# Message stage of a graph network: four units of 12 or 14 tiles a row in place of 13 groups of four

## The diff under test

A row is worked in four units of 14, 12, 14 and 12 tiles instead of 13 groups of four. All transposes of a unit go into one PSUM tile of two banks, and one ScalarE copy takes them out. Each operation of DVE and ScalarE covers a unit. The first two units of a row add up in one accumulator and the last two in another, and each half is read and added to the sums. The lags and the order of the stages are new: PE has gather (lag 1), turn (0), scatter (2); DVE has add (0), rests (1), the sum of a half (3); ScalarE has copy (0), relu (1). Lags count units.

```diff
--- before.py
+++ after.py
@@ -791,20 +791,20 @@
     return row * NB + (NB + b + 1)
-def staged(eng, *stages):
-    def steps(row, before, last=NB):
+def staged(eng, *stages, n=NB):
+    def steps(row, before, last=n):
         for b in range(last):
             for lag, f in stages:
                 if b >= lag:
-                    if last == NB:
+                    if last == n:
                         f(row, b - lag)
                 elif before is not None:
-                    f(before, b - lag + NB)
+                    f(before, b - lag + n)
     steps(0, None)
     with eng.Fori(1, CH) as row:
@@ -1734,128 +1734,162 @@
                 staged(eng, (1, turn), (2, gather), (6, scatter))
+UNITS = ((0, 14), (14, 26), (26, 40), (40, SLOTS))
+NU = len(UNITS)
+LONGEST = max(end - first for first, end in UNITS)
+HALF = UNITS[2][0]
+def by_unit(row, u):
+    return row * NU + (NU + u + 1)
+def tiles_of(u):
+    return range(UNITS[u][0], UNITS[u][1])
+def chunk_at(row, s):
+    return bass.ds(s, 1) if s < CH else bass.ds(row, 1)
+def high_halves(words):
+    return words.bitcast(BF16).rearrange("p (e two) -> p e two", two=2)[:, :, 1]
 def message_first_phase(nc, k):
-    msg_of, msg_back = buffers(6)
-    (three, back3), (two, back2) = buffers(3), buffers(2)
     with Phase(nc, "message") as ph:
-        hot = [ph.sb(f"hot{i}", [P, 2, BT // 2, P, 2], BF16) for i in range(NB)]
-        sel_src = [ph.sb(f"sel_src{i}", [P, BT, P], BF16) for i in range(3)]
-        edge = [ph.sb(f"edge{i}", [P, b - a, D], F32) for i, (a, b) in enumerate(HALVES)]
-        raw = [ph.sb(f"raw{i}", [P, BT, D], F32) for i in range(3)]
-        msg = [ph.sb(f"msg{i}", [P, 3, BT, D], F32) for i in range(6)]
-        psT = [ph.ps(f"psT{i}", [P, BT * P], BF16) for i in range(2)]
-        psG = [ph.ps(f"psG{i}", [P, 512], F32) for i in range(3)]
-        acc = ph.ps("acc", [P, 512], F32)
-        turned, copied = ph.sem("turned"), ph.sem("copied", NB)
+        hot = [ph.sb(f"hot{b}", [P, 2, BT // 2, P, 2], BF16) for b in range(NB)]
+        sel_src = [ph.sb(f"sel_src{i}", [P, LONGEST, P], BF16) for i in range(2)]
+        edge = [ph.sb(f"edge{i}", [P, HALF, D], F32) for i in range(2)]
+        raw = [ph.sb(f"raw{i}", [P, LONGEST * D], F32) for i in range(2)]
+        room = 3 * LONGEST * D
+        msg = [ph.sb(f"msg{u}", [P, room], F32)[:] for u in range(2)] + \
+              [k.wide[:].rearrange("p c d -> p (c d)")[:, n * room:(n + 1) * room] for n in range(2)]
+        thirds = ph.sb("thirds", [P, D], F32)
+        psT = ph.ps("psT", [P, 2 * 1024], BF16)
+        psG = [ph.ps(f"psG{i}", [P, 1024], F32) for i in range(2)]
+        acc = [ph.ps(f"acc{i}", [P, 512], F32) for i in range(2)]
+        turned, copied = ph.sem("turned"), ph.sem("copied", NU)
         hot_in = [ph.sem(f"hot_in{b}") for b in range(NB)]
-        gathered, added, made = ph.sem("gathered", NB), ph.sem("added", NB), ph.sem("made", NB)
-        scattered, row_read = ph.sem("scattered", NB), ph.sem("row_read", 1)
-        rest_made, cut = ph.sem("rest_made"), ph.sem("cut", NB)
-        thirds = ph.sb("thirds", [P, D], F32)
+        gathered, added, made = ph.sem("gathered", NU), ph.sem("added", NU), ph.sem("made", NU)
+        scattered, half_read = ph.sem("scattered", NU), ph.sem("half_read", 4)
+        rest_made, parted = ph.sem("rest_made"), ph.sem("parted", NU)
         here_in = [ph.sem(f"here_in{i}") for i in range(2)]
         ph.begin()
         rows = k.edge_rows.rearrange("(p t) d -> p t d", p=P)
+        def size(u):
+            return UNITS[u][1] - UNITS[u][0]
+        def part(u, m):
+            return msg[u][:, m * LONGEST * D:(m * LONGEST + size(u)) * D]
+        def unit_of_last(b):
+            return max(u for u, (first, end) in enumerate(UNITS) if first < (b + 1) * BT)
         with nc.Block() as block:
             @block.sync
             def _(eng):
                 with eng.Fori(0, CH) as row:
                     for b in range(NB):
-                        for n, (first, end) in enumerate(HALVES):
-                            if b * BT == first:
-                                eng.wait_ge(added, done(row, end // BT - 1 - NB))
-                                eng.dma_start(edge[n][:], rows[:, bass.ds(row * SLOTS + first, end - first), :])\
-                                   .then_inc(here_in[n], 16)
-                        eng.wait_ge(scattered, done(row, b - NB))
+                        for half in range(2):
+                            if b == half * (HALF // BT):
+                                eng.wait_ge(added, by_unit(row, 2 * half + 1 - NU))
+                                eng.dma_start(edge[half][:], rows[:, bass.ds(row * SLOTS + half * HALF, HALF), :])\
+                                   .then_inc(here_in[half], 16)
+                        eng.wait_ge(scattered, by_unit(row, unit_of_last(b) - NU))
                         eng.dma_start(hot[b][:].rearrange("p n q s m -> p (n q s m)"), kept_hots(k.kept_dst, row, b))\
                            .then_inc(hot_in[b], 16)
             @block.vector
             def _(eng):
-                def add(row, b):
-                    eng.wait_ge(gathered, done(row, b))
-                    eng.wait_ge(made, done(row, b - back3[b]))
-                    half = int(b * BT >= HALVES[0][1])
-                    first, last = (HALVES[half][n] for n in (0, 1))
-                    if b * BT == first:
+                def add(row, u):
+                    n, half = size(u), u // 2
+                    at = UNITS[u][0] - half * HALF
+                    eng.wait_ge(gathered, by_unit(row, u))
+                    eng.wait_ge(made, by_unit(row, u - 2))
+                    if u % 2 == 0:
                         eng.wait_ge(here_in[half], row * 16 + 16)
-                    s = b * BT - first
-                    eng.tensor_tensor(flat(raw[three[b]][:]), psG[three[b]][:, 0:BT * D],
-                                      flat(edge[half][:, s:s + BT, :]), ALU.add).then_inc(added, 1)
-                def part_rests(row, b):
-                    m = msg[msg_of[b]]
-                    high = m[:].rearrange("p n t d -> p (n t d)").bitcast(BF16)\
-                        .rearrange("p (n e two) -> p n e two", n=3, two=2)[:, :, :, 1]
-                    eng.wait_ge(made, done(row, b))
-                    eng.tensor_tensor(flat(m[:, 1, :, :]), flat(m[:, 0, :, :]), high[:, 0, :], ALU.subtract)\
+                    eng.tensor_tensor(raw[u % 2][:, 0:n * D], psG[u % 2][:, 0:n * D], flat(edge[half][:, at:at + n, :]),
+                                      ALU.add).then_inc(added, 1)
+                def part_rests(row, u):
+                    eng.wait_ge(made, by_unit(row, u))
+                    eng.tensor_tensor(part(u, 1), part(u, 0), high_halves(part(u, 0)), ALU.subtract)\
                        .then_inc(rest_made, 1)
-                    eng.wait_ge(rest_made, row * NB + (b + 1))
-                    eng.tensor_tensor(high[:, 2, :], flat(m[:, 1, :, :]), high[:, 1, :], ALU.subtract)\
-                       .then_inc(cut, 1)
-                def add_row(row, b):
-                    if b == NB - 1:
-                        eng.wait_ge(scattered, done(row, b))
-                        eng.tensor_reduce(thirds[:], acc[:, 0:3 * D].rearrange("p (n c) -> p c n", n=3),
-                                          AX_X, ALU.add).then_inc(row_read, 1)
-                        eng.wait_ge(row_read, 2 * row + 2)
+                    eng.wait_ge(rest_made, row * NU + (u + 1))
+                    eng.tensor_tensor(high_halves(part(u, 2)), part(u, 1), high_halves(part(u, 1)), ALU.subtract)\
+                       .then_inc(parted, 1)
+                def add_half(row, u):
+                    if u % 2 == 1:
+                        half = u // 2
+                        eng.wait_ge(scattered, by_unit(row, u))
+                        eng.wait_ge(half_read, row * 4 + (2 * half + 4))
+                        eng.tensor_reduce(thirds[:], acc[half][:, 0:3 * D].rearrange("p (n c) -> p c n", n=3),
+                                          AX_X, ALU.add).then_inc(half_read, 1)
+                        eng.wait_ge(half_read, row * 4 + (2 * half + 5))
                         here = flat(k.sums[:, bass.ds(row, 1), 0:D])
-                        eng.tensor_tensor(here, here, thirds[:], ALU.add).then_inc(row_read, 1)
-                staged(eng, (0, add), (1, part_rests), (3, add_row))
+                        eng.tensor_tensor(here, here, thirds[:], ALU.add).then_inc(half_read, 1)
+                staged(eng, (0, add), (1, part_rests), (3, add_half), n=NU)
             @block.scalar
             def _(eng):
-                def copy(row, b):
-                    eng.wait_ge(turned, row * NB + (b + 1))
-                    eng.wait_ge(gathered, done(row, b - back3[b]))
-                    eng.copy(flat(sel_src[three[b]][:]), psT[two[b]][:]).then_inc(copied, 1)
-                def rectify(row, b):
```

(64 more changed lines are left out.)

## What the kernel has to compute

```python
src = edge_index[0]
dst = edge_index[1]
msg = jax.nn.relu(x[src] + edge_attr)
aggr = jax.ops.segment_sum(msg, dst, num_segments=x.shape[0])
h = (1.0 + EPS) * x + aggr
h = jax.nn.relu(h @ W1.T + b1)
h = jax.nn.relu(h @ W2.T + b2)
return h @ W3.T + b3
```

## The kernel as it stood

| what | value |
|---|---|
| median of 3 runs | 6469.55 us |
| range | 6467.05 to 6487.05 us |
| the profiled execution's own time | 6471.33 us |
| its span | 6469.3 us |
| DVE busy | 5422.2 us (84%) |
| PE busy (matmul) | 4315.1 us (67%) |
| ScalarE busy | 2820.2 us (44%) |
| mean granted clock of PE | 0.782 |

### Its profile

One profiled execution on the slowest core, in us unless ns is written; L12 is line 12 of the kernel. 1 busy time (PEld: TensorE's weight loads), 2 busy tenths in 40 slices (PEclk: granted clock), 3 DMA queues, 4 the chain that ended last, 5 costly groups with the idle time before them and its releaser, 6 DMA issues. The chain is left out here.

```text
span 6469.3 us, 252412 instructions
## 1 busy us (share of the span) xinstructions
PE 4315.1 (67%) x77257; PEld 3766.6 (58%) x77552; DVE 5422.2 (84%) x15996; ACT 2820.2 (44%) x10366; POOL 2093.7 (32%) x2033
## 2 busy tenths in 40 slices
PE   3566638996884887266665555556666666488887
PEld 3456537885884665255555444546666666377776
DVE  7999989996558888688888788878888888899887
ACT  0000007775884666165655555541111111277665
POOL 0355520003663666044444444433233323000000
PEclk6677769998997999666666655667777777699999
DMA  7500008995884999199999999987777777488886
GB/s 309 231 0 0 0 8 312 336 336 173 250 251 164 345 346 345 37 312 299 296 301 289 280 283 280 285 253 243 240 239 234 236 240 242 149 312 304 308 295 228
DMA packets 1198213, 1551.17 MB, mean 240 GB/s; under 512 B 372186, under 2 KB 701814, under 8 KB 1191720
## 3 DMA queue, kind: packets, MB, share of 16 engines
q1 hardware_dynamic: 1146408, 1496.07, 69.3%
q0 software_dynamic: 51584, 52.90, 2.5%
HBM read 903.11 MB, written 645.39 MB: 239 GB/s over the span
## 5 line engine op out<-in xcount | busy, mean ns | idle before, releaser
L723 POOL DMA_INDIRECT edge_rows<-p_ranked_rows,p_ranked_index x686 | 715.0, 1042 | 863.0 <-DMA p_ranked_rows<-in_edge_attr 657.3
L931 ACT CAST p_conv_counts<-p_conv_psA 128x512 bf16<-128x512 f32 x1274 | 732.8, 586 | 239.4 <-PE p_conv_psA L952 198.1
L1405 ACT ACTIVATE p_ranked_unused<-p_ranked_psR 128x128 bf16<-128x128 f32 x2548 | 674.1, 287 | 0.0
L964 PE MATMUL p_conv_acc<-table,p_conv_counts 128*128 128x192 bf16 x5096 | 633.6, 246 | 57.2 <-DVE sums L911 57.2
L131 DVE TENSOR_TENSOR p_conv_hot<-iota_twice,by_dst 128x512 bf16<-128x512 bf16 x1862 | 640.7, 415 | 7.9 <-PEq L104 4.5
L723 POOL DMA_INDIRECT edge_rows<-p_attend_rows,p_attend_index x338 | 345.1, 1021 | 788.5 <-DMA p_attend_rows<-in_edge_attr 694.7
L1567 ACT ACTIVATE p_attend_msg<-p_attend_logit 128x16 f32<-128x16 f32 x637 | 135.2, 216 | 1036.8 <-DVE p_attend_logit L1530 686.6
L1429 PE MATMUL p_ranked_psQK<-qm,p_ranked_sel 128*128 (+1 forms) x7644 | 482.0, 188 | 155.7 <-DMA p_ranked_hot<-kept_src 56.8
L952 PE MATMUL p_conv_psA<-p_conv_hot 128*128 128x128 bf16 x5096 | 550.8, 219 | 40.4 <-DMA p_conv_hot<-kept_dst 26.3
L1598 PE MATMUL p_attend_acc<-p_attend_msg,p_attend_hot_src 128*128 128x204 bf16 x2548 | 455.4, 317 | 177.9 <-DVE sums L1557 130.2
L1586 PE MATMUL p_attend_psV<-kv,p_attend_sel 128*128 128x64 bf16 x7644 | 436.9, 218 | 190.3 <-DVE p_attend_msg L1539 189.9
(11 more groups left out here) (290 smaller groups left out, 12474.1 us busy)
## 6 DMA issues: line engine op xcount, KB each, us to landing
kept_dst<-p_conv_hot SPq DMA_DIRECT2D x637, 256.0 KB, 2.3
kept_src<-p_layer_hot SPq DMA_DIRECT2D x637, 256.0 KB
p_ranked_nodes<-slot_rows SPq DMA_DIRECT2D x637, 256.0 KB, 5.6
kept_sel<-p_ranked_sel SPq DMA_DIRECT2D x637, 256.0 KB, 5.2
p_attend_sel<-kept_sel SPq DMA_DIRECT2D x637, 256.0 KB, 3.9
p_message_hot<-kept_dst SPq DMA_DIRECT2D x637, 256.0 KB, 5.5
p_conv_hot<-kept_dst SPq DMA_DIRECT2D x343, 256.0 KB
edge_rows<-sums SPq DMA_DIRECT2D x7, 11648.0 KB, 95.3
```

The lines of the kernel that those rows point to most:

```text
L723: eng.indirect_dma_start(k.edge_rows, bass.IndirectOffsetOnAxis(self.index[b][:, t:t + 1], 0), self.rows[b][:, t, :], None, bounds_check=k ...
L931: eng.copy(flat(counts[counts_of[b]][:]), psA[bank_of[b]][:]).then_inc(copied, 1)
L964: last = eng.matmul(acc[:, 0:3 * width].rearrange("p (a n c) -> p a n c", a=1, n=3), counts[counts_of[b]][:, j, :], table[:, inner, :, 0:w ...
L1405: last = eng.activation(unused[:, three[b], t, :], psR[two[b]][:].rearrange("p (q s m) -> p q s m", s=P, m=2) [:, t // 2, :, t % 2], ACT.R ...
```

## Timing with the edit

The edit cost 8.0% of the run time.

The kernel takes 6992.28 us (6990.1 to 7000.17, 4 runs) against 6472.08 us for the kernel before in the same comparison: ratio 1.080, 95% interval 1.078 to 1.082. The change costs 520 us. (The kernel before was measured again beside the experiments and took 6486 and 6480 us there; a difference between two kernels from different comparisons is good to some 15 us.) The message stage alone went from about 820 us to about 1340 us; the stages ahead of it start it at nearly the same moment of the span.

What follows compares the result with a forecast made beforehand. The prediction took a loop between PE and DVE to bound the message stage: 196 steps of 5.45 us make 1068 us, 250 more than now, 6720 at full clock; 70 us for PE's clock gives 6790 us, range 6700 to 6940.

Steps and rivals of the forecast that it cites:

- The loop: In the message stage, gather u, add u, rests u-1, scatter u-1 and gather u+1 wait in turn; only the turn overlaps DVE.
- Saved DVE work does not help: In the message stage, DVE operations fall from 39 to 12 a row, DVE work to some 13 us, yet the loop lengthens it.
- Length of the loop at full clock: Message-stage step: gather 1.14, DVE 3.0, scatter 1.11, about 0.2 for ends and hand-overs, 5.45 us; 196 steps cost 250 us more.
- The clock: PE rests 2.4 us a step; a half to third of its 2.25 us doubled, step nearer 5.9 us; 70 us taken.
- Copy, relu and transfers under the loop: In the message stage, ScalarE's copy and relu and the transfers fit under the loop, with no time added for them.

## Looking back

### Why the direction was right and the size too small

The change cost 520 us (6992 against 6472 us), and the main cause is the new order of the pipeline. Gather of unit u on PE, its add on DVE, the rests (the cutting into bf16 parts) of unit u-1 on DVE behind it, scatter of u-1 on PE and gather of u+1 form one loop with nothing of PE alongside but the transposes. Exchanging only the two DVE stages, so that the rests come ahead of the add, brought the time to 6660 us. Giving the old groups of four the new lags and order made that kernel 7476 us. With the loop in place the loss splits into about 310 us for the loop at full clock and about 210 us for PE's lower clock inside it: with PE's pause filled by repeated transposes, the clock was full and the mean step fell from 6.83 to 5.76 us (6793 us in all).

**The loop: right.** The forecast named this loop from the order of the stages and the waits, and said that only the transposes would run beside DVE. In the trace after, each of the 196 adds waits for a gather, 685 us in all, and PE stands at least 1.5 us ahead of each scatter until the second rest is done. The kernel before ran its scatters four groups behind the gathers, and DVE was 0.91 busy in the stage; after, it is 0.49 busy.

**Saved DVE work does not help: right.** DVE operations, the row sums apart, went from 39 to 12 a row, and DVE's busy time fell by 94 us, with no gain in time. The forecast took 1.0 ns an element and 160 ns fixed, which is 0.93 and 1.06 us for 768 and 896 elements; the add takes 0.96 and 1.09 us:

```profile
L1820 DVE TENSOR_TENSOR p_message_raw<-p_message_psG,p_message_edge 128x896 f32<-128x896 f32 x98 | 107.0, 1092 | 431.1 <-PE p_message_psG L1876 431.1
L1820 DVE TENSOR_TENSOR p_message_raw<-p_message_psG,p_message_edge 128x768 f32<-128x768 f32 x98 | 93.8, 958 | 253.7 <-PE p_message_psG L1876 253.7
```

**Length of the loop at full clock: 5.45 us forecast, 5.76 measured.** The forecast added gather, three DVE operations, scatter and hand-overs. The run with PE's pause filled by repeated transposes, at full clock, has DVE's three operations at 3.20 us with the hand-over, scatter at 1.15 and gather to the next add at 1.41. The forecast had 3.0, 1.11 and 1.14, and 0.2 for ends and hand-overs, in all 0.3 us less a step. It took the second rest for as long as the others, though its mean in the trace before was already longer, 450 ns against 416 for a group of four:

```profile
L1798 DVE TENSOR_TENSOR p_message_msg<-p_message_msg 128x256 bf16<-128x256 f32 x637 | 286.8, 450 | 21.7
L1795 DVE TENSOR_TENSOR p_message_msg<-p_message_msg 128x256 f32<-128x256 f32 x637 | 265.2, 416 | 23.4 <-ACT p_message_msg L1822 22.9
```

On 896 elements it is 1.20 us against 1.08. Over 196 steps the term is 61 us too small.

**The clock: the step that failed.** The forecast saw that PE would pause in every step and lose clock, and pointed to a stage of the kernel before with PE 0.68 busy and a clock of 0.72. It took it that a third to a half of PE's 2.25 us of gather and scatter a step would double, and put that at 70 us. It is about 210 us. The pieces of PE that set the step, scatter and gather, take 3.63 us in the mean step instead of the 2.56 they take at full clock: 1.07 us more, 210 us over the stage. The run with the pause filled shows it in the whole time, 199 us less. The forecast's premise was near the truth and its arithmetic was not: doubling a third to a half of 2.25 us adds 0.75 to 1.1 us a step, 147 to 220 us over the stage. Worked out so, with nothing else changed, the forecast would have been 6870 to 6940 us.

Windows over one step of the changed kernel with the lower clock (us, busy time of PE, PEld, DVE, ACT and POOL, granted clock, DMA share, GB/s) show where:

```profile
6207.30:6208.20 0.90, 0.53 (x10) 0.35 (x7) 0.90 (x2) 0.00 (x0) 0.00 (x0) 1.00 0.76 291
6208.60:6209.60 1.00, 0.00 (x0) 0.00 (x0) 0.97 (x2) 0.92 (x1) 0.00 (x0) 1.00 0.85 273
6209.60:6210.50 0.90, 0.00 (x0) 0.00 (x0) 0.79 (x1) 0.90 (x2) 0.00 (x0) 0.75 0.85 237
6210.60:6212.70 2.10, 2.10 (x14) 1.96 (x15) 0.00 (x0) 0.47 (x1) 0.00 (x0) 0.50 0.62 254
6212.80:6214.20 1.40, 1.40 (x40) 1.40 (x39) 0.00 (x0) 0.00 (x0) 0.00 (x0) 0.76 0.15 13
```

Transposes and the first part of PE's pause are at full clock, where it gains nothing; late in the pause it falls, the whole scatter behind it runs at 0.50, and it recovers within the gather. Three of four steps are of this kind; in one of the three the clock falls only 0.2 us into the scatter. The granted clock as a mean over a stage weighs pauses like work; the median of the scatter matmul, 362 ns against 247, says more. The Trainium skill, "TensorE: Matmul & The Clock Gate", section "What's actually happening", names an idle and a busy state of this clock, 1.2 and 2.4 GHz. The trace agrees: the scatter matmuls gather at 247 and 362 ns, and the stage's 0.81 is a mean of stretches at 1.00 and at 0.50.

**Copy, relu and transfers under the loop: right for the changed kernel.** The forecast let them cost nothing. PE waited 3.3 us in all for the copies. Loading the one-hots of the two groups of four that two units share in halves, each as soon as its unit is scattered, changed the time by 1 us (6991 us). Transfers come up only once the loop is open: with the rests ahead of the add a clean step takes 4.3 us and the mean one 5.1, since PE waits up to 3.3 us for one-hots. Loading the shared groups in halves there gave back only 27 us (6633 us). In that trace PE waits once in each row, 2.5 us in the mean, for one-hots that are issued behind the 832 KB load of edge features; 49 such waits would be some 125 us of the 153 us by which that kernel is slower than the one before (an estimate; no run moved this load, so the cause is not shown).

The missing 200 us are thus 61 us for the length of the loop and 140 us for the clock.

### What to carry to other kernels

When work is cut into longer pieces and the lags are cut with it, write down for each engine the order of its stages and follow the waits around: if a stage's input is made behind an operation that needs this engine's own last output, the two engines take turns, and the step is the sum of both. A saved instruction then helps only where it stands in that sum; here 27 DVE operations fewer a row came with 520 us more, and the exchange of two stages on one engine was worth 332 us. Where such a loop makes TensorE pause, price scatter and gather behind the pause at the lower clock, piece by piece (here three of four scatters), and not by the stage's mean clock. Then look at the order of the loads in their queue: one that waits for a late buffer holds up those behind it.

### What the runs showed of the hardware

More matmul work made the kernel faster. Some 1.3 us of repeated transposes a step, inside a pause that TensorE had anyway, raised the granted clock from 0.81 to 1.00 and took 199 us off the time.

The clock did not fall evenly, and the length of the pause does not tell where. Three scatters of four ran at the lower clock and the fourth did not, in the same order through the whole stage (steps of 7.5, 6.8, 7.5, 5.5 us). In the changed kernel TensorE stood 1.6 to 2.7 us ahead of the scatters at the lower clock and 1.5 to 2.0 us ahead of those at full clock. When the one-hots of the groups that two units share were loaded earlier, and nothing else was changed, the transposes ended sooner and the pause ahead of the fourth scatter grew to some 2.7 us, as long as ahead of the other three; it stayed at full clock, and the kernel's time was the same (6991 us). In that run, a scatter of 14 tiles at the lower clock and one of 12 at full clock:

```profile
6208.79 2.42 PE L1897 MATMUL p_message_acc<-wide,p_message_hot 128*128 128x192 bf16 x14 [2.59 <-DVE wide L1837]
...
6216.05 1.21 PE L1897 MATMUL p_message_acc<-wide,p_message_hot 128*128 128x192 bf16 x12 [2.66 <-DVE wide L1837]
```

Nor does the busy share of the records order the clock. In the kernel before with the new lags and order, a loop of 2.8 us with pauses of 0.9 us ahead of its scatters, the clock stayed at 0.50 throughout, with PE 0.66 busy; in the changed kernel PE was 0.63 busy at a mean clock of 0.81. (A record is longer at the lower clock, so the share itself depends on it.)
